# A transformer block with experts on one core: order of queues at a stage border, split operations, and extra matrix products ahead of the routing

### Which function is being tuned?

```python
h = patches @ W_proj.T + b_proj + pos_emb            # 64 images x 36 rows x 256
h = h + attention_block(layernorm(h))                # 8 heads, delta rule over 36 rows, Wo, W1/gelu/W2
z = layernorm(h)
for _ in range(2):                                   # LOOPS
    zn = z * rsqrt(mean(z * z) + 1e-6) * norm_w
    scores = softmax(zn @ router_w)                  # 8 experts, the best two, normalized
    z = z + sum(cw[:, e] * ((silu(zn @ w1[e]) * (zn @ w3[e])) @ w2[e]) for e in range(8))
return h + z
```

### What was edited?

In the first stage the two offsets of the variance move from VectorE to ScalarE, GpSimd takes both roots in one operation, and the transposes of unit u-2 come behind the first third of projection u. In the second stage the end of each solve is cut into nine steps of a third each, one GpSimd product too, and the time slices of the solve are set anew. At the border the last unit's norm, its root and its store move into the third stage; three late pieces are loaded in front of them, each late piece has its own place in what will be the low halves, and the stored halves are loaded on the same queue behind the pieces. ScalarE's queue now stores the normed rows. In each round, dense fp16 products of an index table, whose result nothing reads, are put before each wide unit's transposes and between and behind the products that find the rows' places.

```diff
@@ first stage, ScalarE and GpSimd
+            def offsets(u):
+                act.wait_ge(order, 1 + (u + 1) * LINKS)
+                if u >= 2:
+                    act.wait_ge(root_ready, u - 1)
+                var = m.first_mv[:, u, :, 1]
+                nc.scalar.activation(offset[u % 2][:, 0:TPU], var, ACT.Copy, bias=EPS)
+                nc.scalar.activation(offset[u % 2][:, TPU:2 * TPU], var, ACT.Copy, scale=1.0 + EPS, bias=EPS * EPS).then_inc(var_ready, 1)
...
-                nc.gpsimd.tensor_tensor(m.rstd[0:TT, TPU:2 * TPU], m.vareps[0:TT, TPU:2 * TPU], m.minus_half[0:TT, 0:TPU],
+                nc.gpsimd.tensor_tensor(m.first_root[0:TT, u, :], offset[u % 2][0:TT, :], m.minus_half[0:TT, 0:2 * TPU],
                                         ALU.pow).then_inc(root_ready, 1)
...
-                nc.gpsimd.tensor_tensor(m.first_root[0:TT, u, :], m.vareps[0:TT, 0:TPU], m.minus_half[0:TT, 0:TPU], ALU.pow).then_inc(root_ready, 1)
@@ first stage, TensorE
+                    if j == 0 and u >= 2:
+                        turn_over(u - 2)
...
             project(0)
             project(1)
-            for u in range(UNITS):
-                turn_over(u)
-                if u + 2 < UNITS:
-                    project(u + 2)
+            for u in range(2, UNITS):
+                project(u)
+            turn_over(UNITS - 2)
+            turn_over(UNITS - 1)
@@ second stage, VectorE: solve
-                if k == STEPS - 2:
-                    finish(b)
-                    return 1.1
-                if k == STEPS - 1:
-                    halves(b)
-                    return 1.7
+                if k >= FINISH:
+                    part, r = divmod(k - FINISH, 3)
+                    (finish, upper, lower)[part](b, r)
+                    return 0.5
...
-                    at_b, at_k = solve(at_b, at_k, 10.0)
+                    at_b, at_k = solve(at_b, at_k, 13.0)
...
-            rows_done(UNITS - 1)
-            last_norm(UNITS - 1)
+            m.last_rows = lambda: (rows_done(UNITS - 1), last_norm(UNITS - 1))
@@ third stage, SyncE
+            for i in range(3):
+                bring_raw(i)
+            m.last_store()
             sp.wait_ge(m.n_stored, 16 * 2)
             for w in range(EARLY_WIDE, RU):
                 sp.dma_start(spread(m.wide_n[:, w, :]), m.wide_rows(m.n_d)[w]).then_inc(n_loaded, 16)
-            for i in range(LATE_PIECES):
-                if i >= 3:
-                    sp.wait_ge(w_lo, ONE + i - 2)
-                sp.dma_start(raw[:, i % 3, :], m.experts[EARLY_PIECES + i]).then_inc(w_raw[i % 3], 16)
+            for i in range(3, LATE_PIECES):
+                bring_raw(i)
+            for src, dst, (t0, t1) in ((m.ehi_d, m.experts_hi, (0, EARLY_PIECES // 2)), (m.ehi_d, m.experts_hi, (EARLY_PIECES // 2, EARLY_PIECES)),
+                                       (m.elo_d, m.experts_lo, (2 * LATE_PIECES, EARLY_PIECES)), (m.elo_d, m.experts_lo, (0, 2 * LATE_PIECES))):
+                if t0 == 0 and dst is m.experts_lo:
+                    sp.wait_ge(w_lo, ONE + LATE_PIECES)
+                sp.dma_start(dst[:, t0:t1, :], src[:, t0:t1, :]).then_inc(w_loaded, 16)
@@ third stage, TensorE
+            def spin(bank, times):
+                for _ in range(times):
+                    nc.tensor.matmul(m.ps[:, bank, 0:512], flat(row_tab[:])[:, 0:128], flat(row_tab[:])[:, 0:512], start=True, stop=True)
+
             def turn_over(r, u, b):
+                if u >= 2:
+                    pe.wait_ge(zt_taken, u - 1 + since(r)(zt_taken))
+                if u == 0 and r == 0:
+                    pe.wait_ge(tables, 2)
+                if u == 0 and r >= 1:
+                    pe.wait_ge(back[0], 16 + since(r - 1)(back0))
+                spin(2 * b, 4 if u else 7)
...
                     last.then_inc(spread_used, 1)
+                    spin(XT, 1)
+                spin(XT, 8)
@@ third stage, ScalarE
+            def rows_out(r, u):
+                act.wait_ge(zn_ready, u + 1 + since(r)(zn_ready))
+                act.dma_start(zn_rows[u], stage[u % 2]).then_inc(zn_stored[u % 2], 16)
...
-            weights(0)
```

More of the change, by code:

```diff
@@ L70 @@
         xt_lo up1_ready up3_ready silu_ready g_ready gt_ready gt_hi gt_lo y_ready y_taken scattered0 scattered1 back0 back1 back2 back3
-        used stored0 stored1 base_ready out_stored w_loaded tables w_hi w_lo w_raw0 w_raw1 w_raw2 n_loaded h_loaded""".split()
+        used stored0 stored1 base_ready out_stored w_loaded tables w_hi w_lo w_raw0 w_raw1 w_raw2 w_raw3 w_raw4 w_raw5 n_loaded h_loaded""".split()
 class Chain:
@@ L145, in phase_tokens @@
         piece = [sb(f"piece{p}", [128, RP], F32) for p in range(2)]
+        offset = [sb(f"offset{p}", [TT, 2 * TPU], F32) for p in range(2)]
         p_stage = sb("p_stage", [128, KP * D], F32)
@@ L231, in _ @@
                     split_x(u + 2)
+                if u + 1 < UNITS:
+                    weights(u + 1)
+                offsets(u)
                 if u >= 1:
                     split_nt(u - 1)
-                if u + 1 < UNITS:
-                    weights(u + 1)
             split_nt(UNITS - 1)
@@ L336, in norms @@
                 assert chain.n == LINKS, chain.n
[L337 to L343, removed]
                 if u + 1 < UNITS:
                     weights(u + 1)
-                dve.wait_ge(root_ready, 2 * u + 1)
+                dve.wait_ge(root_ready, u + 1)
                 if u >= 2:
@@ L350, in norms @@
                     ins = nc.vector.scalar_tensor_tensor(n_tok[p][:, j, :], hv(j), m.first_mv[:, u, j, 0:1],
-                                                         m.rstd[:, TPU + j:TPU + j + 1].to_broadcast([TT, D]), ALU.subtract, ALU.mult)
+                                                         m.first_root[:, u, TPU + j:TPU + j + 1].to_broadcast([TT, D]), ALU.subtract, ALU.mult)
                 ins.then_inc(n_ready, 1)
+                if u >= 1:
+                    split_nt(u - 1)
             def split_nt(u):
@@ L390, in phase_attend @@
     m.var_ready, m.root_ready = var_ready, root_ready
+    m.fed_taken = y_taken
     m.n_loaded, m.n_stored, m.h_stored = m.sems["moe"][-2], n_stored1, h_stored
@@ L424, in phase_attend @@
         THIRD = SEQ // 3
-        STEPS = SEQ + 5
+        FINISH = SEQ + 3
+        STEPS = FINISH + 9
         LINKS = 8 + 4 * (SEQ - 2) + 1 + 8
@@ L789, in prepare @@
                 nc.gpsimd.tensor_tensor(beta_k[:], gate[:, 0, :], rk[b % 2][:, 0, :], ALU.mult).then_inc(inv, 1)
-                kk = gram[:, :, SEQ:2 * SEQ]
-                nc.gpsimd.tensor_tensor(kk, kk, rk[b % 2][:, 0, :].unsqueeze(1).to_broadcast([128, SEQ, SEQ]), ALU.mult).then_inc(masks, 1)
+                for r in range(3):
+                    kk = gram[:, THIRD * r:THIRD * (r + 1), SEQ:2 * SEQ]
+                    ins = nc.gpsimd.tensor_tensor(kk, kk, rk[b % 2][:, 0, :].unsqueeze(1).to_broadcast([128, THIRD, SEQ]), ALU.mult)
+                ins.then_inc(masks, 1)
             def begin(b):
@@ L849, in _ @@
                     inverse_root(LATE, 1)
-            unit_root(last_root(UNITS - 1))
+            m.last_root = lambda: unit_root(last_root(UNITS - 1))
         @block.vector
@@ L922, in column, with finish, upper, lower @@
                     dve.wait_ge(solved, ONE + b + 1)
[L924 to L943, removed]
+            def finish(b, r):
+                if r == 0:
+                    dve.wait_ge(inv, ONE + 3 * b + 3)
+                part = third(r)
+                chain.behind(nc.vector.tensor_tensor(wt(b)[part], wt(b)[part],
+                                                     rk[b % 2][:, 1, THIRD * r:SEQ].unsqueeze(1).to_broadcast([128, THIRD, SEQ - THIRD * r]), ALU.mult))
+            def upper(b, r):
+                if r == 0:
+                    dve.wait_ge(cleared, ONE + 1)
+                    dve.wait_ge(w_free, ONE + b)
+                chain.behind(nc.vector.tensor_scalar(w_out[:, :, 0:SEQ][third(r)], wt(b)[third(r)], QS, None, ALU.mult))
+            def lower(b, r):
+                ins = nc.vector.scalar_tensor_tensor(w_out[:, :, SEQ:2 * SEQ][third(r)], wt(b)[third(r)], QS, w_out[:, :, 0:SEQ][third(r)],
+                                                     ALU.mult, ALU.subtract)
+                if r < 2:
+                    chain.behind(ins)
+                else:
+                    ins.then_inc(mixed, 1)
+                    assert chain.n == LINKS * (b + 1), chain.n
             def step(b, k):
@@ L1090, in _ @@
                 if u == 0:
-                    at_b, at_k = solve(at_b, at_k, 10.0)
+                    at_b, at_k = solve(at_b, at_k, 13.0)
                     assert at_b == LATE
                 elif at_b == LATE:
-                    at_b, at_k = solve(at_b, at_k, 6.5 if u < SOLVE_UNITS else 10.5)
+                    at_b, at_k = solve(at_b, at_k, 6.5 if u < SOLVE_UNITS else 13.0)
                 assert u < SOLVE_UNITS or at_b > LATE
-            rows_done(UNITS - 1)
-            last_norm(UNITS - 1)
```

(49 more changed lines are left out.)

### What does the profiler show before the change?

How to read it: one execution, slowest core, us unless ns; L and a number is a source line. 1 busy time by engine, 2 the same in 40 slices (tenths; PEclk the granted TensorE clock), 3 DMA queues, 4 the chain that set the end, 5 groups by cost and what they waited for, 6 DMA issues and landing times.

```text
span 1216.5 us, 24420 instructions
## 1 busy us (share of the span) xinstructions
PE 984.3 (81%) x8284; PEld 712.6 (59%) x8285; DVE 713.2 (59%) x1915; ACT 561.2 (46%) x1110; POOL 457.9 (38%) x352
## 2 busy tenths in 40 slices
PE   6869898877769988998862559999995679999990
PEld 6756555444647875787752526666664546666660
DVE  6845469788468686776740654444444754444445
ACT  4549887666464547477520732323332523232320
POOL 5740074541874425423111123444430146443430
PEclk9989999899899998999985569999997579999996
DMA  7303422131201011365529341111114211111116
GB/s 230 123 18 86 121 44 74 23 103 39 75 12 34 10 42 32 120 215 170 207 88 386 109 147 57 53 60 52 58 50 173 78 41 56 56 56 56 53 47 241
DMA packets 87409, 112.31 MB, mean 92 GB/s; under 512 B 48896, under 2 KB 62816, under 8 KB 86304
## 3 DMA queue, kind: packets, MB, share of 16 engines
q1 hardware_dynamic: 75328, 72.68, 18.8%
q0 software_dynamic: 8256, 22.56, 5.9%
q10 hardware_dynamic: 3744, 15.99, 3.6%
HBM read 70.51 MB, written 40.69 MB: 91 GB/s over the span
## 4 chain that ended last, share of the span: by engine, by line
PE 52%; DVE 17%; issue 8%; ACT 8%; DMA 5%; POOL 3%; SPq 0%; POOLq 0%; DVEq 0%; ACTq 0%
PE ps L1433 18%; PE ps L1453 9%; PE ps L471 5%; PE ps L1443 3%; DVE g_square L915 3%; DVE g_prod L911 3%; DMA e_raw<-experts_dram 2%; PE ps L1394 2%; PE ps L549 2%; PE ps L589 2%; PE ps L493 2%; POOL wall_lo L822 2%; PE ps L1423 2%; PE ps L488 2%; PE ps L537 1%
## 5 line engine op out<-in xcount | busy, mean ns | idle before, releaser
L1353 POOL DMA_INDIRECT y_d<-e_ys,e_target x86 | 85.2, 990 | 223.8 <-DVE e_ys L1717 220.1
L1543 ACT ACTIVATE e_gt_h<-ps 128x512 f16<-128x512 f32 x86 | 51.4, 597 | 226.4 <-PE ps L1443 226.4
L1433 PE MATMUL ps<-experts_hi,e_xt_h 128*128 x344 | 131.9, 383 | 0.6 <-ACT e_xt_h L1534 0.4
L1433 PE MATMUL ps<-experts_hi,e_xt_l 128*128 x344 | 131.7, 383 | 0.0
L1433 PE MATMUL ps<-experts_lo,e_xt_h 128*128 x344 | 131.6, 383 | 0.0
L1705 DVE SCALAR_TENSOR_TENSOR e_raw<-ps,e_raw 128x512 f32<-128x512 f32 x86 | 59.5, 692 | 101.1 <-PE ps L1433 101.0
L1343 POOL DMA_INDIRECT e_raw<-zn_d,e_token x86 | 83.9, 976 | 59.1 <-DVE e_token L1670 32.0
L1709 DVE TENSOR_TENSOR e_gt_l<-ps,e_gt_h 128x512 f16<-128x512 f32 x86 | 59.5, 692 | 66.6 <-ACT e_gt_h L1543 66.6
L1453 PE MATMUL ps<-experts_hi,e_gt_h 128*128 x344 | 93.8, 273 | 3.1 <-DVE e_gt_l L1709 3.1
L1453 PE MATMUL ps<-experts_lo,e_gt_h 128*128 x344 | 93.8, 273 | 0.0
L1453 PE MATMUL ps<-experts_hi,e_gt_l 128*128 x344 | 93.8, 273 | 0.0
(11 more groups left out here) (261 smaller groups left out, 2851.2 us busy)
## 6 DMA issues: line engine op xcount, KB each, us to landing
t_xin<-x_dram SPq DMA_DIRECT2D x8, 864.0 KB, 4.7
e_wide<-y_d SPq DMA_DIRECT2D x8, 768.0 KB, 6.1
gram_d<-g_gsb SPq DMA_DIRECT2D x128, 40.5 KB
g_gram<-gram_d SPq DMA_DIRECT2D x4, 1296.0 KB, 6.3
g_square<-experts_dram SPq DMA_DIRECT2D x10, 512.0 KB, 6.5
experts_hi<-ehi_d ACTq DMA_DIRECT2D x2, 2304.0 KB, 15.1
experts_lo<-elo_d ACTq DMA_DIRECT2D x2, 2304.0 KB, 20.7
zn_d<-e_wide SPq DMA_DIRECT2D x12, 384.0 KB, 2.4
```

The costliest lines, as they stand in the source:

```text
L1353: nc.gpsimd.indirect_dma_start(m.y_d, bass.IndirectOffsetOnAxis(ap=target[:, q:q + 1], axis=0), ys[q % 2][:], None).then_inc(scattered[q % ...
L1433: last = nc.tensor.matmul(m.ps[:, 2 * p + c, :], x, w[:, bass.ds(e * (KD * FE) + k * FE, FE)], start=(n == 0), stop=(n == 3 * KD - 1))
L1543: nc.scalar.activation(gt_h[:], m.ps[:, GT, :], ACT.Copy).then_inc(gt_hi, 1)
```

### How fast was the old version?

| what | value |
|---|---|
| median of three runs | 1214.04 us |
| the profiled execution's own time | 1218.32 us |
| its span in the profile | 1216.5 us |
| TensorE / VectorE / ScalarE / GpSimd busy | 984.3 / 713.2 / 561.2 / 457.9 us |
| share of the chain that ended last: TensorE, VectorE, issue, ScalarE, DMA, GpSimd | 52%, 17%, 8%, 8%, 5%, 3% |
| mean granted clock of TensorE | 0.91 of full |

### Did it help?

The edit saved 2.5% of the run time.

The kernel takes 1184.38 us after the change (median of four runs, 1183.21 to 1188.9), against 1214.48 us before: a ratio of 0.9753 with a 95% interval of 0.9726 to 0.978, which is 30 us less.

A forecast was written before the change was run, and what follows sets the result against it. The prediction took a load, a late expert piece sharing the DMA engines with the stored halves, to bound the kernel at the border of second and third stage. Terms: 29 + 3 + 2 + 6 + 1 = 41 us, so 1173 us, range 1160 to 1190.

The forecast's parts named there:

- The border, forecast 29 us: Border of second and third stage: pieces loaded first, halves passing under logits and sorting, end the logits near 660 us, saving 29 us.
- The way to slower that was forecast: Border: one queue carries halves at 150 GB/s, 63 us from 650 us; extra products cost 8 us: 1222 us; slower 0.02.
- The solves' ends, forecast 1 us: Second stage: splitting the ends of the solves is worth 1 us.
- The first stage, forecast 6 us: First stage: TensorE waits 12.3 us for normed rows; later transposes hide most of it, saving 6 us.
- The extra products, forecast 3 and 2 us: Rounds' fronts: extra products lift TensorE from clock 0.50, saving 3 us in the second round and 2 us in the first.

### Why was the prediction right, and where its sum was not?

The forecast was 1173 us with a range of 1160 to 1190 us, faster; the measured 1184.4 us lies inside. The direction was right, and so was what bounded the kernel: a late expert piece at the border of the second and third stage. Three terms of the sum were mis-sized, two too high and one too low, so that the sum missed by only 11 us is in part luck.

**Main cause of the measured gain.** Two things made most of the 30 us. First, at the border of the second and third stage ScalarE, and TensorE behind it, no longer stand 27.22 us in front of an expert piece that competes with 9.4 MB of stored halves. With the order of these loads and stores put back alone the kernel took 1196.35 us, 12.0 us more. With the last norm put back in front of the border alone it took 1187.18 us, 2.8 us more, which is within the spread of executions; its trace shows the gather 3.1 us later. Second, the end of each solve no longer keeps VectorE for 7 us from the projections' splits; with these ends in two long steps and the old time slices the kernel took 1192.31 us, 7.9 us more. The steps and the slices were not undone apart; that it is the steps is argued from the trace, where at the first solve's end alone the lead over the kernel before grows from 5.6 to 11.1 us. The extra products give 4.4 us (1188.74 us without them). Together these are 27.1 of the 30.1 us, or some 23 us if the 2 us are taken off by which the kernel before was slower in the batch of the first and the last of these runs.

**The border, forecast 29 us.** The step said that the logits end near 660 us and that the gather lands about 25 us behind them. From the reading of the last feed-forward result to the copy of the last logits the time fell by about 31 us, somewhat more than forecast, because the products began 3.4 us after it and ScalarE set a pace of 2.9 us a unit. What failed is the second half: the gather landed 37.3 us behind the logits (685.1 less 647.9) and not 25 us, since the loads were taken to pass under the sorting for nothing. The sorting itself kept its 18 us, and VectorE was ready at 665.9 us. But the gather also needs the stores of the normed rows, and those shared the DMA engines with the loads: the first took 12.85 us and the next 6.74 us in place of 2.4 us, so that the gather was issued at 682.1 us. Without the halves' loads the kernel took 1169.44 us, 14.9 us less. The halves themselves landed at 664.4 us, before the 675 us that the forecast gave them. But six loads of h, the rows that the kernel adds in at its end (2.4 MB), stood behind them on the same queue and came under the stores too; the second store ran beside these alone. The forecast had no term for either. So the stretch to the gather shrank by 15.9 us and not by 29 us: half of the removed wait came back as a new one. Being on time for its own reader did not make the big load harmless.

This agrees with the Trainium skill, "DMA: Bandwidth & Descriptors", section "Issuing engines are not separate DMA queues": transfers of all issuing engines run on the same 16 DMA engines and interleave. The normed rows had a queue of their own here, ScalarE's, and their store was still five times as long (12.85 against 2.4 us).

That the loads of h now come ahead of the gather also gave something that was not forecast: the gather landed in 3.08 us in place of 5.98 us, which is the 2.4 us by which the first round's loop became shorter in the trace. With the old order it took 5.58 us again.

The way to slower that was forecast, one queue that brings the halves at 150 GB/s, did not come: with halves and other loads on SyncE's queue the transfers ran at 384 to 437 GB/s from 635 to 660 us.

**The solves' ends, forecast 1 us.** They were worth 6.5 and 7.9 us in two runs, the time slices that went with them included. The step looked only at the work, which is the same, and not at what waits behind it: ScalarE's copy waits for the split on VectorE, and TensorE for the copy. The three kernels with long ends read the last feed-forward result at 633.1 to 633.7 us, the five with short ends at 621.9 to 626.9 us. These five differ by up to 5 us though their second stages are all but the same, so the 10.4 us between the kernels before and after are not to be had to the microsecond.

**The first stage, forecast 6 us.** It gave 0.9 us (79.5 against 80.4 us at the first product of the second stage), and even that is within the scatter: the seven traces with the new first stage have this product at 78.0 to 81.1 us. The step took the wait for normed rows to be a gain when it goes. It went, from 12.3 to 5.1 us, but five waits for the patches' low halves of GpSimd, 5.7 us, stand in its place. This was read from the traces and not tested alone.

**The extra products, forecast 3 and 2 us.** The sum of 5 us was right (4.4 us), its place was not: in the traces all of it came in the second front, where a unit's transposes and logits fell from 3.7 to 1.9 us, and with its four products to 3.25 us. In the first front it makes no difference to the gather (58.4 us from the last result without the products, 58.8 us with them), since the stores end last there.

So the border was put 13 us and the first stage 5 us too high, and the solves 5 to 7 us too low, which leaves about the 11 us between forecast and result. What stays open: 3 to 7 us of the gain were not assigned by the runs, and the effects were each measured by undoing one part, so what two parts share is not separated; nor are the halves separated from the loads of h behind them.

### What carries over to other kernels?

When a long load is moved off the critical path, list every small transfer that falls under it in its new place, and give each one the time that transfers take while the DMA engines are full; the queue it is on does not shelter it. List with it what stands behind the long load on its queue, since that moves too. On an engine that feeds a pipeline beside long work, cut that work into pieces no longer than the pipeline's slack: the sum of the work says nothing of what it holds up. And when a wait disappears from a loop, look for the next engine with the same period before counting it as gained.

### What did the runs show of the hardware?

TensorE stayed at a granted clock of 0.50 (1.2 GHz) although it was busy for 4.99 of 5 us, with fp32 transposes and logits of 8 columns. With seven dense fp16 products of 512 columns in front and four more per unit the same front ran at 1.00 from 910 to 920 us. A full busy row is thus no sign of a full clock.

A store of 384 KB landed in 12.85 us while another queue loaded at 437 GB/s, and in 2.5 us when those loads were left out.

The reading of the last feed-forward result lay between 621.9 and 626.9 us in the five kernels whose second stage is the same. So single traces do not resolve differences of under 5 us in that stage, and the 7.9 us for the solves' ends rest on the timed runs.
